# Graph rows beside two heads of product-key attention: Relu inside the attention, compare and add at the end of the odd step

### Which function is being tuned?

```python
def gnn(h, adj, W, a):                    # h: 3327 x 128, adj: 3327 x 3327 of 0/1
    Wh = h @ W
    e = Wh @ a[:128] + (Wh @ a[128:]).T
    e = where(e > 0, e, 0.2 * e)
    attention = softmax(where(adj > 0, e, -9e15), axis=1)
    return elu(attention @ Wh)

def ffn(x, Wq_pk, pk_keys, Wq, keys_table, values_table, Wo):     # 8 heads
    q = heads(x @ Wq) * 128 ** -0.5
    kv_scores, ind = product_key_top16(x, Wq_pk, pk_keys)  # 2 x 128 sums, top 16, top 16 of their pairs
    k = einsum('bnhk,bnhkd->bnhd', kv_scores, keys_table[ind])
    v = einsum('bnhk,bnhkd->bnhd', kv_scores, values_table[ind])
    attn = softmax(causal(q @ k.T))
    return heads_joined(attn @ v) @ Wo

x = x + gnn(layernorm(x), adj, W, a)
x = x + ffn(layernorm(x)[None], ...)[0]
```

### What does the change do?

In the odd step ScalarE makes the next row's Relu pieces between the attention's copies, the rest of them behind the attention, and the weights (the exponentials of the top 16) come behind the attention, too. VectorE's compare and add of the next row stand at the end of the odd step, and the even step has the sum with the maximum alone. The odd step's denominator moves from ahead of the search into it. In the prologue the first search stands ahead of row 1's denominator, and row 3's compare and add come at its end. In the last steps the search for the largest score stands ahead of the remaining mixes.

```diff
                     if there(0):
                         act.wait_ge(q_ps, base + (i + 1))
                         nc.scalar.activation(qT[:, :], ps_q, ACT.Copy, scale=SCALE).then_inc(q_ready, 1)
-                    if there(2) and m is None:
+                    if there(2) and not beside_row(first, i):
                         weights(base + (i + 2), q)
...
+                    n_relu = PIECES if r is not None and r + 1 < NT else 0
+                    n_attend = chunks(first, i - 2) if there(-2) else 0
...
                             copy(prT[:, k, 0:width], psT[k][:, 0:width]).then_inc(pT_ready, 1)
                             if early and c == LONG - 1:
                                 exponentials()
+                            if c < n_relu and c + 1 < n_attend:
+                                row_relu_piece(r + 1, c)
+                    relu_left = range(max(min(n_attend - 1, n_relu), 0), n_relu)
                     if there(-2):
                         act.wait_ge(rrec_ready, base + (i - 1))
...
+                    for k in relu_left:
+                        row_relu_piece(r + 1, k)
+                    if r is not None:
+                        weights(base + (i + 2), q)
...
-                        elif k - n_parts < n_relu:
-                            row_relu_piece(r + 1, k - n_parts)
...
             row_mask1(2)
             row_end(0)
             row_mask2(2)
             row_norm(0)
             row_mask3(2)
+            search(0, 0, 0, nothing, nothing)
             row_denominator(1)
-            search(0, 0, 0, nothing, nothing)
             search(1, 1, 1, nothing, nothing)
+            row_end(1)
             row_denominator(2)
-            row_end(1)
             weigh2(weigh1(0, 0), 0)
             row_norm(1)
             row_end(2)
+            row_mask1(AHEAD)
+            row_mask2(AHEAD)
             restart()
...
                     if m is not None:
-                        row_mask1(m)
-                        row_mask2(m)
+                        row_mask3(m)
                         tile_denominator()
-                        row_mask3(m)
...
                     if r is not None:
                         row_end(r)
-                        tile_denominator()
...
-                        if m is None and r is None:
+                        if m is None:
                             tile_denominator()
...
                     else:
+                        if i < NT:
+                            largest()
                         for k in range(5, TOP):
                             mix(k)
-                        largest()
+                        if i >= NT:
+                            largest()
+                    if r is not None and r + 1 < NT:
+                        row_mask1(r + 1)
+                        row_mask2(r + 1)
```

More of the change, by code:

```diff
@@ L860, in section @@
                         n_parts = 0
-                    n_relu = PIECES if r is not None and r + 1 < NT else 0
                     def piece(k):
@@ L881, in section @@
                             piece(c)
-                        for k in range(chunks_of[t], n_parts + n_relu):
+                        for k in range(chunks_of[t], n_parts):
                             piece(k)
@@ L896, in _ @@
             steps = [0]
+            masked = {}
             def step(ins):
@@ L912, in restart @@
                 steps[0] = 0
+                masked.clear()
             for room in (wh_ready, kv_ready, pv_done):
@@ L959, in _ @@
             pieces = [(N * k // PIECES, N * (k + 1) // PIECES) for k in range(PIECES)]
-            masked = {}
             def row_mask1(r):
@@ L978, in row_mask3 @@
                 for k, (a, b) in enumerate(pieces):
-                    need(masked[r][k])
+                    if r in masked:
+                        need(masked[r][k])
                     to = row[:, N:N + 1] if k == PIECES - 1 else gtop[:, k:k + 1]
@@ L1113, in _ @@
                 row_mask3(r)
-                if r == 0:
-                    row_denominator(0)
+            row_denominator(0)
             row_mask1(2)
```

### What did one profiled run look like?

How to read it: one execution, slowest core, us unless ns; L and a number is a source line. 1 busy time by engine, 2 the same in 40 slices (tenths; PEclk the granted TensorE clock), 3 DMA queues, 4 the chain that set the end, 5 groups by cost and what they waited for, 6 DMA issues and landing times.

```text
span 4509.1 us, 54877 instructions
## 1 busy us (share of the span) xinstructions
PE 2784.4 (62%) x14056; PEld 2086.2 (46%) x14056; DVE 3428.8 (76%) x12526; ACT 1910.5 (42%) x4419; POOL 3224.3 (72%) x3340
## 2 busy tenths in 40 slices
PE   4555666777785566735675456745676356744577
PEld 3444555555553345523454344523455235533455
DVE  4889988887787677767787677867777777877774
ACT  3444555565663234513443234522344234532345
POOL 0677777666677777777777777777777777777774
PEclk9667788888997678957897678966898678976789
DMA  3445544444333333333333333333333333333332
GB/s 82 115 126 144 138 127 120 124 118 110 99 106 106 105 105 106 107 106 106 105 106 108 106 106 106 107 106 106 106 106 108 105 106 106 107 107 109 108 109 67
DMA packets 173879, 490.07 MB, mean 109 GB/s; under 512 B 55117, under 2 KB 62923, under 8 KB 170219
## 3 DMA queue, kind: packets, MB, share of 16 engines
q0 software_dynamic: 159744, 436.42, 34.0%
q1 hardware_dynamic: 13802, 49.92, 4.4%
HBM read 484.42 MB, written 1.70 MB: 108 GB/s over the span
## 4 chain that ended last, share of the span: by engine, by line
POOL 44%; DVE 19%; issue 18%; PE 10%; ACT 6%; DMA 3%; SPq 0%; POOLq 0%; DVEq 0%; ACTq 0%
POOL gath L435 44%; DVE psV L1155 6%; DMA gath<-in_kv_table,rowi 3%; PE psO L575 3%; DVE rneg L1196 3%; PE psS L597 2%; PE psO L514 2%; ACT short L818 2%; ACT short L660 1%; DVE srow L972 1%; PE psT L556 1%; ACT srow L711 1%; DVE part L1083 1%; PE psT L497 1%; DVE srow L981 1%
## 5 line engine op out<-in xcount | busy, mean ns | idle before, releaser
L435 POOL DMA_INDIRECT gath<-in_kv_table,rowi x3328 | 3222.7, 968 | 1236.8 <-issue 992.9
L1155 DVE SCALAR_TENSOR_TENSOR psV<-gath,wmix,psV 128x256 f32<-128x256 f32 x2912 | 1396.5, 480 | 535.3 <-DMA gath<-in_kv_table,rowi 512.8
L575 PE MATMUL psO<-vals,prT 128*128 128x128 f32 x5616 | 970.4, 331 | 954.9 <-ACT prT L660 954.9
L575 PEld LDWEIGHTS psO<-vals,prT 128*128 128x128 f32 x5616 | 882.7, 241 | 1022.8 <-ACT prT L660 905.8
L597 PE MATMUL psS<-keys,qT 128*128 128x512 f32 (+3 forms) x1568 | 812.1, 662 | 150.8 <-ACT keys L660 131.9
L660 ACT ACTIVATE prT<-psT 128x512 f32<-128x512 f32 (+3 forms) x979 | 513.2, 547 | 554.1 <-PE psT L556 455.7
L597 PEld LDWEIGHTS psS<-keys,qT 128*128 128x128 f32 x1568 | 292.6, 216 | 590.5 <-issue 234.5
L660 ACT ACTIVATE srow<-psS 128x512 f32<-128x512 f32 (+2 forms) x628 | 342.4, 553 | 415.4 <-PE psS L597 350.7
L760 ACT ACTIVATE fexp<-fin,fneg 128x16 f32<-128x16 f32 x208 | 63.7, 306 | 758.6 <-DVE fneg L1055 758.6
L556 PE MATMUL psT<-ident,srow 128*128 128x128 f32 x2256 | 375.9, 300 | 0.0
L1196 DVE TENSOR_REDUCE rneg<-srow 128x1 f32<-128x3072 f32 (+25 forms) x162 | 324.4, 2002 | 30.6 <-ACT srow L660 30.6
(11 more groups left out here) (152 smaller groups left out, 4182.4 us busy)
## 6 DMA issues: line engine op xcount, KB each, us to landing
gath<-in_kv_table,rowi POOLq DMA_INDIRECT x3328, 2.8
srow<-in_adj SPq DMA_DIRECT2D x24, 1455.6 KB
srow<-in_adj SPq DMA_DIRECT2D x23, 207.9 KB
out_x<-xs SPq DMA_DIRECT2D x25, 64.0 KB
keys<-in_adj SPq DMA_DIRECT2D x1, 1455.6 KB
vals<-in_adj SPq DMA_DIRECT2D x1, 1455.6 KB
wq_now<-in_Wq SPq DMA_DIRECT2D x8, 64.0 KB, 2.6
wo_now<-in_Wo SPq DMA_DIRECT2D x8, 64.0 KB, 2.1
```

Of the source, the lines that this page charges most:

```text
L435: pool.indirect_dma_start(gath[:, q, k, :], None, kv_table, bass.IndirectOffsetOnAxis(ap=rowi[:, q, k:k + 1], axis=0))\
L575: one = mm(psO[:, 0:D], prT[:, turn_parity(first, i, c), b * P:(b + 1) * P], vals[:, own(first, i), j, :], start=(j == 0), stop=(j == tile ...
L1155: one = v.scalar_tensor_tensor(dst, gath[:, q, k, :], wmix[:, q, k:k + 1], kv_sum, ALU.mult, ALU.add)
```

### What were the times without the change?

| | |
|---|---|
| time, median of 3 runs | 4513.81 us (4511.88 to 4514.39) |
| profiled execution, its own time | 4510.93 us |
| its span | 4509.1 us |
| PE busy | 2784.4 us (62%) |
| DVE busy | 3428.8 us (76%) |
| ACT busy | 1910.5 us (42%) |
| POOL busy | 3224.3 us (72%), 3328 gathers |
| chain that ended last | POOL 44%, DVE 19%, issue 18%, PE 10%, ACT 6% |

### What was expected?

Beside graph rows GpSimd's gathers wait 87 us for VectorE's lists; two thirds, 58 us, return before a chain of about 45 us a pair binds, and later gather-bound steps keep the gain: 4455 us, between 4425 and 4490.

### Faster or slower?

The edit saved 2.4% of the run time.

The changed kernel takes 4403.38 us (median; 4402.48 to 4404.09), the kernel before 4513.61 us on the same chip: 110.2 us less, a ratio of 0.9756 with a 95% interval of 0.9739 to 0.9773.

The account below looks back on a forecast made before the run.

Parts of the forecast that it names:

- GpSimd's holes between 600 and 1200 us, 87 us: Beside the graph rows GpSimd stands still 33.4, 29.9 and 23.5 us, waiting for row lists that VectorE writes.
- both of VectorE's waits: From 900 to 1200 us VectorE waits 39.0 us for Relu pieces and 16.8 us for exponentials' sums; both go.
- only two thirds, 58 us, come back: Beside graph rows, 58 of GpSimd's 87 us of waits are regained, as another chain ends next.
- the chain through scores, exponentials, row transposes and denominator: Near 950 us this chain ends next at about 45 us a pair, against VectorE's work about 41 and GpSimd's 43.
- the start and the end bring a few microseconds at most: The reordered start and end of the kernel are worth a few microseconds at most.
- ScalarE no longer waits for the search's result ahead of the odd attention: In the odd step ScalarE's 3.13 us wait ahead of the attention goes, as the weights now follow the attention.
- the place of the compare and the add on VectorE changes nothing but the next normalization's time: VectorE's own work stays the same; compare and add merely stand ahead of the next normalization.
- The other way that the forecast named: Relu pieces delay copies TensorE's attention needs; ScalarE becomes the chain, ending near 4530 us; slower was given 0.05.

### Why was the prediction right in its direction and too small in its size?

The main cause is that VectorE no longer waits for ScalarE, at two places, beside the graph rows: for the Relu pieces that the next row's adds need, and for the sums of the exponentials that the odd step's denominator needs. With the Relu pieces put back behind the scores the kernel took 4468.81 us instead of 4403.38, and with the odd step's denominator put back ahead of the search as well, 4509.12 us, against 4513.61 us before the change (4515.71 us beside that last run). VectorE writes the lists that GpSimd's gathers wait for, so its holes were GpSimd's holes.

The forecast was 4455 us, between 4425 and 4490; measured were 4403.38 us. Point by point, where a pair is two steps, a tile of one head and a tile of the other, beside one graph row, and tiles are counted in the order of their gathers:

- That GpSimd's holes between 600 and 1200 us, 87 us, are those of VectorE, and that both of VectorE's waits go: right. From 900 to 1200 us the waits were 39.0 and 16.8 us and are gone, and GpSimd's wait for the lists in the whole run fell from 243.9 to 140.6 us, 16.5 us of it ahead of the first gather and 87 us behind it. The late denominator has a price that doesn't reach the gathers: from 600 to 1150 us ScalarE waits 12.8 us for it ahead of the attention's last copy.
- **The step that failed: that only two thirds, 58 us, come back, because the chain through scores, exponentials, row transposes and denominator ends next at about 45 us a pair.** The loop gave 89 us. The pairs that begin with the 27th to the 41st tile take 43.1 to 43.7 us, which is about GpSimd's own time: 32 gathers at 1.25 us and up to 3.4 us by which they are lengthened while VectorE works on the row. The 45 us were an estimate, and in these pairs the chain fits into less. What it lost is VectorE's wait for Relu, as row 21 shows, first before and then after the change (the row's compare, its adds, its first exponential):

```profile
968.55 1.89 DVE L965 TENSOR_SCALAR srow<-srow 128x3327 f32<-128x3327 int32 x1
976.08 4.05 DVE L972 SCALAR_TENSOR_TENSOR srow<-wh,srow 128x831 f32<-128x831 f32 x4 [5.64 <-ACT srow L711]
989.14 1.15 ACT L720 ACTIVATE srow<-srow,gneg 128x1024 f32<-128x1024 f32 x1
```

```profile
910.91 1.89 DVE L974 TENSOR_SCALAR srow<-srow 128x3327 f32<-128x3327 int32 x1
912.71 3.82 DVE L981 SCALAR_TENSOR_TENSOR srow<-wh,srow 128x831 f32<-128x831 f32 x4
927.35 1.15 ACT L720 ACTIVATE srow<-srow,gneg 128x1024 f32<-128x1024 f32 x1
```

The exponential began 20.6 us behind the compare and now begins 16.4 us behind it; from the adds on it is 13.1 and 14.6 us, so nothing behind the wait became faster. After the change this distance from the compare grows from 11.0 us in row 4 to 19.4 us in row 25. VectorE's wait for the row's exponentials is 9.6 us from 900 to 1200 us, 6.9 us of it in the last two rows, where the pairs take 46.0 and 49.1 us: there the chain does end last, as the forecast had it, but not in the pairs ahead of them.

- That the start and the end bring a few microseconds at most: mis-sized. With both as before the kernel took 4420.31 us, so they bring 16.9 us: some 8 us from a first list that is 16.5 us earlier, and 8 us from the last searches for the largest score, which no longer stand behind the last gathers' mixes. Of the 16.5 us about half is lost in the first two tiles; the 9.1 us left at the third tile are still 7.8 us at the 19th. With the loop's 89 us alone the forecast would have been about 4425, and these 17 us give most of the rest.
- That ScalarE no longer waits for the search's result ahead of the odd attention: right, but it counts for nothing. With the weights put back there ScalarE waits 16.2 us again from 600 to 1150 us, and the kernel takes 4402.86 us.
- That the place of the compare and the add on VectorE changes nothing but the next normalization's time: wrong once the waits are gone. With both put back at the head of the even step the kernel took 4431.95 us. There the normalization runs ahead of the compare and no longer between the adds and the sums, and in 14 of 22 rows a gather takes 5 to 7.4 us instead of 0.95. In the kernel before, with the same place but with VectorE's wait for Relu behind the compare and a denominator behind the adds, none took more than 2.77 us. So against the kernel before the new place saves nothing of this kind; it keeps this price from being paid once the waits are gone.
- The other way that the forecast named, ScalarE's copies held up by the Relu pieces, didn't come: the pieces run in what had been waits for transposes, which fell from 72.6 to 30.7 us between 600 and 1150 us.

The costs of putting parts back can't be added up to the 110.2 us. With the Relu pieces and the early denominator back, the loop is longer than before the change: a lead of 9.0 us at the 21st tile is 4.5 us behind at the 47th, and VectorE waits 77.3 us for the Relu pieces from 600 to 1200 us instead of 65.6. Which of the remaining edits costs that wasn't tried, nor the early denominator alone. TensorE's mean granted clock also rose, from 0.90 to 0.99 of full speed from 900 to 1100 us; with the Relu pieces put back it was 0.92, and with the denominator too 0.90. What part of the gain, if any, comes through that clock wasn't separated.

### What carries over to other kernels?

When the engine that bounds a kernel waits for lists from another, add up the holes of both over the same stretch. Where they agree, as here, price the gain of closing them by the bounding engine's own rate (here 43 us a pair), and take a chain off only where a row shows it ending later. Price the start and the end by themselves, since under such a bound much of what they save can be kept, here 17 us. And an order of instructions that is free on its own engine can still lengthen another engine's work.

### What did the runs show of the hardware?

A gather that GpSimd issues is lengthened while VectorE works through the row; most others take 0.95 us. In the changed kernel a gather begun at 431.56 us, ahead of the compare, ended at 434.01, 0.11 us behind the compare's end (432.01 + 1.89); one begun inside another row's compare, at 386.56 us, ended at 389.20, 0.82 us behind the compare's end (386.49 + 1.89). Those during the adds took 1.33 to 1.57 us. With the compare and add put back at the head of the even step, a gather begun 0.26 us into the compare ended only at 449.57, 5.49 us behind the compare's end and past the four adds and the first sum.

The Trainium skill, "SBUF — State Buffer", in the section "Who interferes with whom", says that VectorE and GpSimd share a pair of ports which a VectorE instruction in a two-port mode, as a tensor_scalar can be, holds to its end. The gather that ended 0.11 us behind the compare, a tensor_scalar, agrees with that; the one that went on for 5.49 us behind it doesn't fit a hold by the compare alone, and there the measurement decides. The section also has an instruction with two inputs in SBUF, as the adds have, contend with a GpSimd instruction that reads SBUF; the gathers of 1.33 to 1.57 us during the adds show that something of the kind is at work, not which port it is.
